# Sequence experts with weights as the stationary operand, and the chosen experts' weights fetched from HBM into a ring of six

**Trace summary.** How to read it: one execution, slowest core, us unless ns; L and a number is a source line. 1 busy time by engine, 2 the same in 40 slices (tenths; PEclk the granted TensorE clock), 3 DMA queues, 4 the chain that set the end, 5 groups by cost and what they waited for, 6 DMA issues and landing times.

```text
span 790.4 us, 13629 instructions
## 1 busy us (share of the span) xinstructions
PE 660.2 (84%) x4296; PEld 478.1 (60%) x4297; DVE 462.6 (59%) x1012; ACT 397.7 (50%) x1067; POOL 383.7 (49%) x394
## 2 busy tenths in 40 slices
PE   6510399999599999998488899999999999999975
PEld 4410277787366666665255667766767766766664
DVE  3871033333133333321568888888888888888843
ACT  1100122323234444443266777788877777777771
POOL 1777100000252222100557777768777878877833
PEclk9655599999899999998789999999999999999987
DMA  7941423431110000000000000000000000000000
GB/s 261 430 185 47 133 74 101 113 85 62 40 32 15 13 13 14 7 0 2 0 1 1 1 1 2 2 2 1 1 2 2 1 4 8 5 9 8 5 7 18
DMA packets 21949, 33.71 MB, mean 43 GB/s; under 512 B 2949, under 2 KB 16821, under 8 KB 21249
## 3 DMA queue, kind: packets, MB, share of 16 engines
q1 hardware_dynamic: 14464, 26.37, 9.7%
q0 software_dynamic: 2048, 3.96, 1.7%
q10 hardware_dynamic: 5376, 2.62, 1.1%
HBM read 24.79 MB, written 8.39 MB: 42 GB/s over the span
## 4 chain that ended last, share of the span: by engine, by line
PE 21%; DVE 18%; issue 8%; ACT 4%; POOL 2%; DVEq 0%; POOLq 0%; ACTq 0%
PE bank L1061 5%; DVE t L1188 5%; DVE ss L1177 4%; PE bank L993 3%; PE bank L1078 3%; PE bank L974 3%; PE bank L966 3%; PE bank L1071 3%; DVE pa L1164 2%; DVE xh L1171 2%; DVE qkT L1154 2%; DVE t L1186 2%; ACT sq L1089 2%; ACT pa L1133 1%; POOL kn L1258 1%
## 5 line engine op out<-in xcount | busy, mean ns | idle before, releaser
L1133 ACT ACTIVATE pa<-bank,nb,rn 128x128 f32<-128x128 f32 x256 | 113.3, 461 | 26.5 <-DVE nb L1199 26.5
L737 POOL DMA_INDIRECT gy<-ybuf,gidx x32 | 32.4, 1011 | 138.9 <-SPq L722 128.4
L1252 POOL TENSOR_TENSOR rn<-ss,nhalf 128x8 f32<-128x8 f32 x32 | 52.8, 1649 | 66.0 <-DVE ss L1179 64.5
L573 PE MATMUL bank<-xsT,w 128*128 128x384 f32 (+1 forms) x256 | 79.5, 448 | 1.9 <-DMA w<-in_w 1.9
L661 DVE TENSOR_TENSOR h<-sg,bank 128x384 f32<-128x384 f32 (+1 forms) x64 | 31.2, 488 | 76.8 <-ACT sg L618 76.8
L618 ACT ACTIVATE sg<-bank 128x384 f32<-128x384 f32 (+1 forms) x64 | 28.0, 438 | 84.2 <-PE bank L573 82.5
L1061 PE MATMUL bank<-xhT,w 128*128 128x128 f32 x384 | 51.7, 285 | 19.6 <-DVE t L1188 15.3
L993 PE MATMUL bank<-wqkv,cT 128*128 128x512 f32 x128 | 65.1, 634 | 2.9 <-PEq L722 2.9
L804 ACT ACTIVATE ge<-bank 128x512 f32<-128x512 f32 x48 | 28.7, 597 | 75.7 <-PE bank L848 75.7
L772 DVE SCALAR_TENSOR_TENSOR hseq<-ge,selw,bank 128x512 f32<-128x512 f32 x32 | 23.9, 747 | 68.0 <-ACT ge L804 68.0
L1061 PEld LDWEIGHTS bank<-xhT,w 128*128 128x128 f32 x384 | 46.3, 195 | 26.4 <-issue 24.9
(11 more groups left out here) (157 smaller groups left out, 1591.2 us busy)
## 6 DMA issues: line engine op xcount, KB each, us to landing
w<-in_w SPq DMA_DIRECT2D x8, 512.0 KB, 3.6
xbuf<-zero SPq DMA_DIRECT2D x4, 640.0 KB, 10.4
xs<-xbuf SPq DMA_DIRECT2D x8, 320.0 KB, 4.1
wg<-in_wg SPq DMA_DIRECT2D x1, 2304.0 KB
wu<-in_wu SPq DMA_DIRECT2D x1, 2304.0 KB
wd<-in_wd SPq DMA_DIRECT2D x1, 2304.0 KB
w<-in_w SPq DMA_DIRECT2D x8, 256.0 KB, 3.4
wqkv<-in_wqkv SPq DMA_DIRECT2D x1, 1536.0 KB
```

The source lines that it names most:

```text
L573: ins = nc.tensor.matmul(bank[:, 2 * (u % 2) + j, 0:HALF[k]], w12[:, p, j * FF + f * 128:j * FF + (f + 1) * 128], xsT[:, p, starts[k]:star ...
L1133: ins = nc.scalar.activation(pa[:, par, b, :], bank[:, SB[par], b * S:(b + 1) * S], ACT.Exp, bias=nb[:, k % 2, h:h + 1], scale=rn[:, k % 2 ...
L1252: nc.gpsimd.tensor_tensor(rn[:, k % 2, 8:16], ss[:, k % 2, 8:16], g["nhalf"][:].to_broadcast([128, 8]), ALU.pow).then_inc(rnk_sb, 1)
```

**Old kernel.**

- time, median of 3 executions: 789.62 us (789.25 to 791.88)
- time of the profiled execution: 792.18 us, its span 790.4 us
- TensorE matmul busy in the span: 660.2 us (84%)
- VectorE, ScalarE, GpSimd busy: 462.6, 397.7, 383.7 us
- mean granted TensorE clock: 0.925 of full speed
- first gate matmul of `sequence_experts`, and its last transpose: 215.99 us, 368.72 us
- first matmul of `transformer`: 372.00 us
- TensorE busy from 240 to 360 us: 100%, clock 1.00
- DMA share from 240 to 360 us: 0.00 to 0.07

**Computes.**

```python
def _gemma_mlp(x, gate_w, up_w, down_w):            # 128 -> 512 -> 128
    g = jnp.einsum('bsh,hi->bsi', x, gate_w)
    u = jnp.einsum('bsh,hi->bsi', x, up_w)
    return jnp.einsum('bsi,ih->bsh', jax.nn.gelu(g, approximate=True) * u, down_w)
rw = jax.nn.softmax(router_logits, axis=-1)
w, sel = jax.lax.top_k(rw, 2)                       # per sequence
...
dense_w = jnp.zeros((B, E), x.dtype).at[jnp.arange(B)[:, None], sel].add(w)
out = sum over e of dense_w[:, e] * _gemma_mlp(x, skill_gate[e], skill_up[e], skill_down[e])
out = out + _gemma_mlp(x, shared_gate, shared_up, shared_down)
```

**Patch.** The matmuls of gate and up now have the weights' 128x128 blocks as stationary operand and the transposed tokens as moving operand (four matmuls of 128 columns each), so that their result is already transposed: the four transposes of a unit and ScalarE's copy behind them are gone. The skew is one unit: down of unit j-1 follows gate and up of unit j. Only the shared expert's weights are kept in SBUF. Those of a chosen expert (gate, up and down, 768 KB in one transfer) are fetched for each sequence and choice, 32 times in all, into a ring of six; the first six are issued at the end of `experts`, each later one when its slot's down matmuls are done. The loop over the sequences is written out. GpSimd only issues the gathers, and VectorE writes its results to their final place, without GpSimd's copies. Parts that are removed stand whole in the section on the kernel before.

```diff
--- before.py
+++ after.py
+NW = 6
...
-    table[1] = e * FF
+    table[1] = e
...
-            g["wg"] = sb("wg", [128, E + 1, FF], ctx=moe)
-            g["wu"] = sb("wu", [128, E + 1, FF], ctx=moe)
-            g["wd"] = sb("wd", [128, E + 1, NF * D], ctx=moe)
+            g["wshared"] = sb("wshared", [128, 3 * FF], ctx=moe)
+            g["wsel"] = sb("wsel", [128, NW, 3 * FF], ctx=moe)
+            g["wsel_in"] = [sem(f"chosen_weights{i}") for i in range(NW)]
...
-LATE = [("wg", "wg"), ("wu", "wu"), ("wd", "wd"), ("wqkv", "wqkv"), ("wo", "wo"), ("w1", "w1"),
+LATE = [("wshared", "wshared"), ("wqkv", "wqkv"), ("wo", "wo"), ("w1", "w1"),
...
                 turns(sp, load)
+                for i in range(NW):
+                    load_chosen(nc, sp, a, g, i)
...
-def sequence_experts(nc, g, bank, ybuf, own, sb, sem):
+def load_chosen(nc, sp, a, g, i):
+
+    tile, u = divmod(i, 2)
+    e = sp.value_load(g["sel"][0:1, tile, u:u + 1], min_val=0, max_val=E - 1)
+    sp.dma_start(g["wsel"][:, i % NW:i % NW + 1, :], a["wskill"][:, bass.ds(e, 1), :]).then_inc(g["wsel_in"][i % NW], 16)
+
+
+def sequence_experts(nc, a, g, bank, ybuf, own, sb, sem):
...
-    x1 = sb("x1", [128, 2, D], ctx=own)
     x1Ts = sb("x1Ts", [128, 2, S], ctx=own)
     ge = sb("ge", [128, 2, FF], ctx=own)
-    h = sb("hseq", [128, 2, FF], ctx=own)
     hT = sb("hTseq", [128, 2, FF], ctx=own)
-    cs = sb("cs", [128, 2, D], ctx=own)
...
 
     with nc.Block() as block:
+        @block.sync
+        def _(sp):
+            for i in range(NW, 2 * B):
+
+                before = i - NW
+                sp.wait_ge(down_done, before // 2 * U + before % 2 + 1)
+                load_chosen(nc, sp, a, g, i)
+
...
+            for b in range(B):
+                for k in range(2):
+                    nc.gpsimd.indirect_dma_start(
+                        gy[:, b, k, :], None, ybuf,
+                        bass.IndirectOffsetOnAxis(ap=g["gidx"][:, k, b:b + 1], axis=0),
+                        bounds_check=NSLOT - 1, oob_is_err=False).then_inc(gathered[b], 16)
...
+            def add_experts(k):
+
+                dve.wait_ge(gathered[k], 32)
+                nc.vector.scalar_tensor_tensor(out=xa[:, k % 2, :], in0=gy[:, k, 0, :], scalar=g["gw"][:, 0, k:k + 1],
+                                               in1=g["xtok"][:, k, :], op0=ALU.mult, op1=ALU.add).then_inc(xa_sb, 1)
+                dve.wait_ge(xa_sb, k + 1)
+                nc.vector.scalar_tensor_tensor(out=g["x1"][:, k, :], in0=gy[:, k, 1, :], scalar=g["gw"][:, 1, k:k + 1],
+                                               in1=xa[:, k % 2, :], op0=ALU.mult, op1=ALU.add).then_inc(x1_sb, 1)
+
+            def keep_c(k):
+
+                dve.wait_ge(down_done, U * (k + 1))
+                nc.vector.tensor_copy(g["ctok"][:, k, :], bank[:, C, 0:D]).then_inc(ctok_sb, 1)
+
...
+                    j = k * U + u
+                    dve.wait_ge(ge_sb, j + 1)
+                    dve.wait_ge(u_ps, j + 1)
+                    if j >= 2:
+                        dve.wait_ge(down_done, j - 1)
+                    if u < 2:
+                        nc.vector.scalar_tensor_tensor(out=hT[:, j % 2, :], in0=ge[:, j % 2, :],
+                                                       scalar=g["selw"][:, k, u:u + 1], in1=bank[:, 2 * u + 1, :],
+                                                       op0=ALU.mult, op1=ALU.mult).then_inc(h_sb, 1)
+                    else:
+                        nc.vector.tensor_tensor(hT[:, j % 2, :], ge[:, j % 2, :], bank[:, 2 * u + 1, :],
+                                                ALU.mult).then_inc(h_sb, 1)
+                    if u == 0 and k >= 1:
+                        keep_c(k - 1)
+                    if u == 1 and k + 2 < B:
+                        add_experts(k + 2)
+            keep_c(B - 1)
...
+            def keep_cT(k):
+
+                act.wait_ge(cT_ps, k + 1)
+                shifted_out(g, nc, slice(k, k + 1), bank[:, XT, S:2 * S]).then_inc(cT_sb, 1)
+
+            keep_x1T(0)
+            for k in range(B):
                 for u in range(U):
-                    j, r = k * U + u, (p * U + u) % 2
-                    if within(k, 0, B - 1):
-                        act.wait_ge(gu_ps, j + 1)
-                        wait(act, h_sb, j - 1)
-                        nc.scalar.activation(ge[:, r, :], bank[:, 2 * r, :], ACT.Gelu_apprx_tanh).then_inc(ge_sb, 1)
-                    if (not isinstance(k, int)) or 1 <= j <= U * B:
-                        act.wait_ge(hT_ps, j)
-                        wait(act, down_done, j - 2)
-                        nc.scalar.copy(hT[:, 1 - r, :], bank[:, 5 - r, :]).then_inc(hT_sb, 1)
-                    if u == 0 and within(k, 0, B - 2):
-                        keep_x1T(k + 1, 1 - p)
-                    if u == 2 and within(k, 1, B):
-                        act.wait_ge(cT_ps, k)
-                        shifted_out(g, nc, at(k - 1), bank[:, 7, S:2 * S]).then_inc(cT_sb, 1)
-
-            keep_x1T(0, 0)
-            turns(act, step)
+                    j = k * U + u
+                    act.wait_ge(g_ps, j + 1)
+                    if j >= 2:
+                        act.wait_ge(h_sb, j - 1)
+                    nc.scalar.activation(ge[:, j % 2, :], bank[:, 2 * u, :], ACT.Gelu_apprx_tanh).then_inc(ge_sb, 1)
+                    if u == 0 and k + 1 < B:
+                        keep_x1T(k + 1)
+                    if u == 1 and k >= 1:
+                        keep_cT(k - 1)
+            keep_cT(B - 1)
...
+            def weights(k, u):
+                return g["wshared"][:] if u == 2 else g["wsel"][:, (2 * k + u) % NW, :]
...
+            def gate_up(k, u):
+
+                j = k * U + u
+                if u == 0:
+                    pe.wait_ge(x1T_sb, k + 1)
+                if u < 2:
+                    i = 2 * k + u
+                    pe.wait_ge(g["wsel_in"][i % NW], (i // NW + 1) * 16)
+                if j >= U:
+                    pe.wait_ge(h_sb, j - U + 1)
+                w = weights(k, u)
+                for side, done in enumerate((g_ps, u_ps)):
+                    for f in range(NF):
+                        last = nc.tensor.matmul(bank[:, 2 * u + side, f * 128:(f + 1) * 128],
+                                                w[:, side * FF + f * 128:side * FF + (f + 1) * 128],
+                                                x1Ts[:, k % 2, :], start=True, stop=True)
+                    last.then_inc(done, 1)
+
+            def down(k, u):
+
+                j = k * U + u
+                pe.wait_ge(h_sb, j + 1)
+                if u == 0 and k >= 1:
+                    pe.wait_ge(ctok_sb, k)
+                w = weights(k, u)
+                for f in range(NF):
+                    last = nc.tensor.matmul(bank[:, C, 0:D], hT[:, j % 2, f * 128:(f + 1) * 128],
+                                            w[:, 2 * FF + f * D:2 * FF + (f + 1) * D],
+                                            start=(u == 0 and f == 0), stop=(u == 2 and f == NF - 1))
+                last.then_inc(down_done, 1)
+
+            def turn_c(k):
+
+                pe.wait_ge(ctok_sb, k + 1)
+                pe.wait_ge(x1T_sb, min(k + 3, B))
+                if k >= 1:
+                    pe.wait_ge(cT_sb, k)
+                nc.tensor.transpose(bank[:, XT, S:2 * S], g["ctok"][:, k, :], g["eye"][:]).then_inc(cT_ps, 1)
+
+            turn_x1(0)
             pe.wait_ge(g["late"], N_LATE)
-            turns(pe, step)
+            for k in range(B):
+                gate_up(k, 0)
+                if k >= 1:
+                    down(k - 1, 2)
+                if k + 1 < B:
+                    turn_x1(k + 1)
+                gate_up(k, 1)
+                down(k, 0)
+                if k >= 1:
+                    turn_c(k - 1)
+                gate_up(k, 2)
+                down(k, 1)
+            down(B - 1, 2)
+            turn_c(B - 1)
...
-    gates = lambda skill, shared: c(np.concatenate([skill, shared[None]]).transpose(1, 0, 2))
-    w_down = np.concatenate([f["L1_cond_skill_down"], f["L1_cond_shared_down"][None]])
+    by_row = lambda w: w.transpose(1, 0, 2)
...
-        "wg": gates(f["L1_cond_skill_gate"], f["L1_cond_shared_gate"]),
-        "wu": gates(f["L1_cond_skill_up"], f["L1_cond_shared_up"]),
-        "wd": chunks(w_down, NF), "wqkv": c(f["L1_ffn_wqkv"].transpose(1, 0, 2)), "wo": chunks(f["L1_ffn_wo"], NF),
+        "wskill": c(np.concatenate([by_row(f["L1_cond_skill_gate"]), by_row(f["L1_cond_skill_up"]),
+                                    chunks(f["L1_cond_skill_down"], NF)], 2)),
+        "wshared": c(np.concatenate([f["L1_cond_shared_gate"], f["L1_cond_shared_up"],
+                                     chunks(f["L1_cond_shared_down"][None], NF)[:, 0]], 1)),
+        "wqkv": c(f["L1_ffn_wqkv"].transpose(1, 0, 2)), "wo": chunks(f["L1_ffn_wo"], NF),
```

(147 more changed lines are left out.)

**Effect.** Run time went down by 2.8%.

The changed kernel takes 767.79 us, the median of four executions (767.09 to 769.26), against 789.43 us for the kernel before on the same chip. The ratio is 0.9722, with a 95% interval of 0.9696 to 0.9749: 21.6 us less. 770 us were forecast.

The account below looks back on a forecast made before the run. TensorE, never idle and at full clock, was taken to bound the stage where the change acts. 789.6 - 17.9 (sixteen sequences) - 1.4 (stage's end) - 0.3 (first gather) = 770.0 us, range 765 to 778 us.

Parts of the forecast that it names:

- The price of one sequence: Sequence stage, TensorE: transposes go, one sequence falls from 9.37 to about 8.25 us; sixteen sequences give 17.9 us.
- The price of a split gate and up: Gate and up of a unit as eight matmuls of 128 columns: sixteen passes at 1.78 us, 0.06 us more than before.
- The premise that TensorE alone bounds the stage: Stage where the change acts: TensorE is never idle and its clock is full, so its cost per sequence counts.
- The stage's end: Last gate and up to last down pass: 4.06 us become 1.78; less 0.88 of transposes already counted, 1.4 us gained.
- The start: Start of the sequence stage: the first gather no longer waits for the second pair, some 0.3 us gained.
- The stages before and behind should keep their times: Stages around the changed one: no change in time, as the removed loads were over long before they were needed.
- The fetches: New weight fetches, 1.57 MB a sequence, 194 GB/s at 8.1 us: should hide, as a slice before reached 430 GB/s.
- slow case: Fetches don't hide: at 113 GB/s a sequence takes 13.9 us, kernel near 840 us; chance of slower by over 0.3%: 0.05.

**Why the prediction was right, and which of its terms were not.**

The main cause of the gain is the order of the operands. With the weights' 128x128 blocks stationary, gate and up come out transposed, and the four transposes of each of 48 units go; splitting gate and up into narrow matmuls costs almost nothing. The stage went from 152.35 to 134.41 us, 17.9 of the 21.6 us. With the old operand order put back in the changed kernel, and its transposes, copy and skew with it, the stage took 152.25 us again; with only the loop written out in the kernel before it took 152.38. Neither the loop nor the direct writes have a part in those 17.9 us, and the fetches take 0.1 us from them at most.

**The price of one sequence** was forecast as 9.37 to 8.25 us; it measured 8.26. The price of a split gate and up, taken from the down matmuls of the same form, was 1.78 us against 1.72 for the wide form; it measured 1.78. The premise that TensorE alone bounds the stage held too. Here is one stretch, 240 to 340 us, of the kernel before and then of the changed one. A row has the stretch's length, the busy us of TensorE's matmuls, of its weight loads, of VectorE, ScalarE and GpSimd, then the granted clock, the DMA share and GB/s:

```profile
240.00:340.00 100.00, 100.00 (x537) 67.83 (x536) 32.47 (x63) 42.79 (x97) 24.34 (x39) 1.00 0.05 12
```

```profile
240.00:340.00 100.00, 100.00 (x899) 100.00 (x898) 36.91 (x71) 31.00 (x73) 8.55 (x9) 1.00 0.56 181
```

Matmuls are busy 100% in both, though the second does a sequence in 12% less time, so that number says nothing of what is left. Weight loads went from 68% to 100%. The Trainium skill, Perfetto Trace Analysis, section Identifying the Most-Contended Engine, says that matmul busy time is a poor measure for TensorE and that the busy share of weight loads and the share of peak FLOPs are to be used instead; the two rows agree as far as the matmul share goes, which is the same in both. The Trainium skill, Perfetto Trace Analysis, section Matmuls, says that larger matmuls are more efficient than smaller ones where possible. At full clock that is true here by only 0.06 us in 1.78: a pass of 128 columns takes 0.111 us (1.78 us over sixteen) and one of 512 takes 0.43 (1.72 us over four), 0.108 for each 128 columns. The weight loads fit behind even the narrow passes.

**The stage's end** was forecast to give 1.4 us beyond the sixteen sequences. It gave 0.2 (17.94 less 16 x 1.11). The mistake is a double count. In the old order three down groups are behind the last gate and up, in the new one two, and the forecast booked the third, 0.89 us, as a gain. That group had only moved ahead of the last gate and up, into the part that the price per sequence covers. A further 0.38 us is that the last down group ended 2.16 us after the last gate and up (347.45 to 349.61), where 1.78 was forecast: it waited 0.1 us for VectorE's product, and its recorded length, 1.16 us, is 0.27 us above the 0.89 that a group was priced at.

**The start** was forecast to gain 0.3 us, as the first addition no longer waits for GpSimd's second pair of gathers. From first gather to first gate matmul it went from 5.79 to 5.62 us: 0.2.

**"The stages before and behind should keep their times"** is the step that failed. The gap between the last down pass and the transformer's first matmul fell from 3.66 to 1.58 us. The forecast took that gap as given and never asked which engine ended it. In the kernel before, GpSimd copied the last sequence's result, and its drain of 3.0 us at the block's end was the last of all engines' to end. That row was in the trace before the change, and so was a GpSimd drain of 2.68 us at the end of `route`, so the term could have been priced. The change takes the copies from it, so it drains during the stage and ScalarE, 0.56 us, is the last. With one GpSimd copy put back at the end of the changed kernel the gap was 3.65 us and the kernel took 771.5 us instead of 767.8: 2.1 of these 3.7 us are the gap, and the profiled execution had the transformer's first group at half clock as well, 3.75 us instead of 1.96. With a wait in place of the copy the gap was still 3.46 us.

That the sum came within 2.2 us (770.0 forecast, 767.8 measured) is in part luck: the two terms off by over 1 us had opposite signs, 1.2 us too much at the stage's end and 2.1 too little at the handoff. Stage, handoff and start together make 20.2 of the 21.6 us. The rest, 1.4 us between the medians and 2.7 us between the two profiled executions, is not credited to the change. The first gather came 0.6 us earlier in the changed kernel, but 0.8 us earlier with only the loop written out. The transformer was 2.1 us shorter in the two profiled executions, 1.8 of them in its first group, at half clock before and at full clock after. Over seven kernels' traces it ranged over 4.9 us with nothing in it changed, and whether the shorter handoff makes the full clock likelier behind it is open: all three traces with 0.87 us of idle time ahead of that group had it, and one of four with 2.75 to 2.95 us.

**The fetches** were expected to hide, and did. Without the 26 behind the first six the stage took 134.32 us, 0.1 less. (The forecast's 194 GB/s for them goes by 8.1 us a sequence; by the 8.25 us of its own sum it is 191.) Its slow case, the fetches at 113 GB/s and the kernel near 840 us, took a rate at which the expert stage happened to ask for data as if it were a limit. In the row above the DMA engines moved 181 GB/s at a share of 0.56, and each 768 KB landed in a median of 4.3 us, 9.8 at most, while its slot had over two sequences, more than 16 us, to be filled. The written-out loop caused no stall either: TensorE has no idle time in that stretch.

**What to carry to other kernels.**

Where a matmul's output is transposed before its next use, price the matmul with its operands exchanged: on a TensorE that never idles the transposes' time is the gain, and narrow matmuls cost little more if a row of the same form in the trace shows their weight loads hidden. When a change takes the last instruction of a stage from an engine, look at how each engine leaves the stage; the drain that ends last is a term of the sum. And count a pipeline's tail as whole stage less steady steps, since groups that move across the point where one starts to count look like gains.

**What the runs showed of the hardware that was not expected.**

At the end of the sequence stage's block GpSimd's drain took 3.01 and 2.99 us with a copy just ahead of it and 2.66 us with a bare wait ahead of it, where ScalarE's took 0.56 us, TensorE's 0.38 and VectorE's 0.33. In the kernel before GpSimd's drain took 2.68 us at the end of `route`, but 1.10 us at the end of the transformer. The row of `route`:

```profile
L198 POOLq DRAIN  x1: 2677/2677/2677, 83.2 to 83.2; - x1
```

So the length is not a constant of the engine, and what decides it stays open.

After an idle time of TensorE of the same length the clock was not the same. With 2.95 us of idle time the transformer's first group, four passes, took 3.75 us in the kernel before, at a granted clock of 0.50, and 1.96 us in the kernel before with the loop written out, at 1.00:

```profile
371.24 1.96 PE L988 MATMUL bank<-wqkv,cT 128*128 128x512 f32 x4 [2.95 <-PEq L717]
```

The clock is the third number from the end in the rows of the two stretches, first of the kernel before, then with the loop written out:

```profile
373.00:374.00 1.00, 1.00 (x3) 0.48 (x2) 0.00 (x0) 0.00 (x0) 0.00 (x0) 0.50 0.00 0
```

```profile
371.00:373.00 2.00, 1.76 (x4) 0.87 (x5) 0.00 (x0) 0.00 (x0) 0.00 (x0) 1.00 0.01 4
```

So the length of the idle time alone did not decide the clock behind it. The Trainium skill, TensorE: Matmul & The Clock Gate, section What's actually happening, says that the gate's observation window runs freely, so that the point of transition varies from run to run; these two executions agree, though no row shows the window.

The clock's part shows in the times. Of 19 executions of the kernel before on one chip, nine had a mean granted clock of 0.932 or 0.933 and took 785.12 to 788.32 us, and ten had 0.922 to 0.927 and took 789.57 to 793.28 us. A difference of 1 or 2 us is better read from the stage it belongs to than from the total.
